# Starting a transformer's expert turns at the last beat of the attention stream

**Profile.** One profiled execution on the slowest core, in us unless ns is written; L12 is line 12 of the kernel. 1 busy time (PEld: TensorE's weight loads), 2 busy tenths in 40 slices (PEclk: granted clock), 3 DMA queues, 4 the chain that ended last, 5 costly groups with the idle time before them and its releaser, 6 DMA issues.

```text
span 2440.2 us, 28216 instructions
## 1 busy us (share of the span) xinstructions
PE 2181.5 (89%) x10484; PEld 1115.6 (46%) x10484; DVE 1099.9 (45%) x3081; ACT 703.5 (29%) x1241; POOL 306.3 (13%) x386
## 2 busy tenths in 40 slices
PE   6788999789999999999986888797999689998799
PEld 4222333356666656566563324233566233333455
DVE  2456666345554522322325676573112466664111
ACT  0025455411101011111101454454110145556111
POOL 0111211110000000000013222212000112121000
PEclk8689999989999999999986999898998799999899
DMA  5333322020010010100103221320201333231000
GB/s 144 104 112 117 115 87 79 31 87 1 1 48 1 11 38 1 52 1 1 38 1 103 93 93 64 102 73 19 72 1 47 103 109 114 65 117 34 5 20 20
DMA packets 135024, 141.51 MB, mean 58 GB/s; under 512 B 22451, under 2 KB 123839, under 8 KB 133727
## 3 DMA queue, kind: packets, MB, share of 16 engines
q1 hardware_dynamic: 134167, 139.11, 17.9%
q10 hardware_dynamic: 720, 0.59, 0.1%
HBM read 93.29 MB, written 45.29 MB: 57 GB/s over the span
## 4 chain that ended last, share of the span: by engine, by line
PE 74%; DVE 7%; issue 7%; DMA 6%; POOL 2%; ACT 2%; SPq 1%; ACTq 0%; POOLq 0%; DVEq 0%
PE ps L1983 17%; PE ps L1950 16%; PE ps L1794 6%; PE ps L1770 5%; PE ps L1779 5%; PE ps L1803 4%; DVE mx L1040 4%; PE ps L1957 3%; PE ps L1719 3%; PE ps L1693 2%; DMA q_parts<-arena 2%; PE ps L2099 1%; PE ps L1928 1%; PE ps L1637 1%; DMA arena<-arena 1%
## 5 line engine op out<-in xcount | busy, mean ns | idle before, releaser
L1040 DVE TENSOR_REDUCE mx<-ps 128x1 f32<-128x512 f32 x768 | 501.9, 683 | 288.1 <-PE ps L1770 285.2
L892 ACT ACTIVATE arena<-ps 128x512 f32<-128x512 f32 x768 | 429.6, 600 | 440.8 <-PE ps L1779 437.8
L1770 PE MATMUL ps<-arena 108*128 108x512 bf16 x768 | 309.0, 406 | 58.7 <-DVE mx L1040 39.2
L1779 PE MATMUL ps<-arena 111*128 111x512 bf16 x768 | 298.7, 395 | 20.8 <-DMA arena<-arena 12.0
L1983 PE MATMUL ps<-w_a,arena 128*128 128x288 f32 x1152 | 286.6, 409 | 0.0
L1950 PE MATMUL ps<-h2T,w_a 128*128 128x512 f32 x576 | 272.4, 616 | 2.8 <-ACT h2T L846 2.3
L1983 PEld LDWEIGHTS ps<-w_a,arena 128*128 128x128 f32 x1152 | 217.2, 190 | 67.0 <-issue 9.9
L951 ACT ACTIVATE arena<-ps,w_a 128x512 f32<-128x512 f32 x144 | 88.1, 688 | 470.8 <-PE ps L1957 470.8
L1794 PE MATMUL ps<-arena 128*32 128x512 f32 x1536 | 212.8, 627 | 2.1 <-ACT arena L892 2.1
L1259 DVE TENSOR_TENSOR tmp<-ps,w_a 128x288 f32<-128x288 f32 x64 | 29.3, 457 | 346.4 <-PE ps L1983 346.4
L1779 PEld LDWEIGHTS ps<-arena 111*128 111x128 bf16 x768 | 74.7, 99 | 234.6 <-ACT arena L892 116.9
(11 more groups left out here) (204 smaller groups left out, 2132.4 us busy)
## 6 DMA issues: line engine op xcount, KB each, us to landing
arena<-k_parts SPq DMA_DIRECT2D x48, 432.0 KB
arena<-q_parts SPq DMA_DIRECT2D x48, 432.0 KB
arena<-inverse_sums SPq DMA_DIRECT2D x48, 256.0 KB
q_parts<-arena SPq DMA_DIRECT2D x24, 384.0 KB, 2.8
k_parts<-arena SPq DMA_DIRECT2D x24, 384.0 KB, 3.2
q_parts<-arena SPq DMA_DIRECT2D x24, 256.0 KB, 3.2
k_parts<-arena SPq DMA_DIRECT2D x24, 256.0 KB, 3.4
arena<-in_L_w_mod SPq DMA_DIRECT2D x3, 1944.0 KB, 11.2
```

The source lines that it names most:

```text
L892: nc.scalar.activation(pT[:, step % 2, j * N:(j + 1) * N], ps[:, k % 3, :], ACT.Exp, scale=SCALE).then_inc(exp_done, 1)
L1040: v.tensor_reduce(m[:, t * G + j:t * G + j + 1], psM[:, k % 2, :], AX_X, ALU.max).then_inc(max_done, 1)
L1770: mmul(psM[:, k % 2, :], qT[n % RING][0:KM, j, t * P:(t + 1) * P], kT[n % RING][0:KM, j, :], start=True, stop=True).then_inc(max_mm, 1)
L1779: mmul(ps[:, k % 3, :], kT[n % RING][0:KS, j, kb * P:(kb + 1) * P], qT[n % RING][0:KS, j, :], start=True, stop=True).then_inc(s_mm, 1)
```

**Timings so far.**

- profiled execution: 2442.13 us, span 2440.2 us
- busy share: TensorE, VectorE, ScalarE, GpSimd: 89%, 45%, 29%, 13%
- mean granted TensorE clock, share of full: 0.934
- granted clock at 474 to 516, 1679 to 1717, 2249 to 2287 us: 0.70, 0.73, 0.73
- TensorE busy in these three stretches: 24.22 of 42, 20.14 of 38, 20.28 of 38 us
- first layer, from turn 0 to turn 1, and turn 1 to turn 2: 514.10 to 558.41 us, 558.41 to 599.97 us
- third layer, from turn 0 to turn 1, and turn 1 to turn 2: 2286.07 to 2325.23 us, 2325.23 to 2361.92 us
- turn 8: last output tile of turn 7 ends, first QR product: 849.59 us, 853.98 us

**Computes.**

```python
# x: (4, 512, 288), 16 heads of 18, hidden 1152
h = modulate(layernorm(x), shift, scale)
x = x + gate_msa * (softmax(q k^T) v @ w_proj + b_proj)
xn = modulate(layernorm(x), shift2, scale2)
# first layer
logits = xn @ w_gate                        # 4 experts
top, idx = top_k(logits, 2); g = softmax(top)
cw = sum(one_hot(idx) * g)                  # weight of each expert for each row
moe = sum_e cw[e] * (gelu(xn @ w1[e] + b1[e]) @ w2[e] + b2[e])
x = x + gate_mlp * moe
# behind the first layer: U = qr(P); x += (x U) (expm(A(cond)) - I) U^T
# second and third layer
x = x + gate_mlp * (gelu(xn @ w1 + b1) @ w2 + b2)
```

**Patch.** The program of TensorE no longer projects, transposes and gates the last batch between the stream and turn 0. The four projections stand in gaps 5 to 8 of turn 0, the three transposes in gaps 2 to 4 of turn 1, and the gate product in gap 6 of turn 1. VectorE and ScalarE are put in the same order: the last batch is normalised between output tiles of turn 0 and modulated in turn 1. The top two run in two parts, for batches 0 to 2 ahead of turn 0 and for batch 3 in turn 1, with scratch in the normalised rows' tile. Reflections move from turns 0 to 7 to turns 2 to 9, and series, QR and squarings are spread over turns 10 to 15 by a table. In all three layers turn 3 alone waits for the modulated rows of the last batch. The diff, cut:

```diff
+def rotation_work():
+    gaps = {}
+    for q in range(2, 10):
+        for i, s in enumerate((1, 3, 5, 7, 9, 10, 11)):
+            gaps[q, s] = ("reflection", HH_MLP + HH_TURN * (q - 2) + i)
+    for q in (10, 11):
+        for i, s in enumerate((1, 3, 5, 7, 9, 10)):
+            gaps[q, s] = ("series", 6 * (q - 10) + i)
+        for i, s in enumerate((0, 2, 4, 6, 8)):
+            gaps[q, s] = ("qr", 5 * (q - 10) + i)
+    for q in range(12, 16):
+        for i, s in enumerate((1, 3, 5, 7)):
+            gaps[q, s] = ("square", 4 * (q - 12) + i)
+        for i, s in enumerate((0, 2)):
+            gaps[q, s] = ("qr", 10 + 2 * (q - 12) + i)
+    return gaps
...
-        top = at(M_HID, 6 * NT * E * E)
+        top = xhat[:, :, :].rearrange("p t c -> p (t c)")
...
# ScalarE
-                rows_modulated(l, "T2", B - 1)
+            def gates_exp(part):
+                act.wait_ge(s_top_in, part + 1)
+                d = top[:, 0:(NT - TB if part == 0 else TB) * E]
+                nc.scalar.activation(d, d, ACT.Exp).then_inc(s_top_exp, 1)
...
+                        if e == 0 and b == 1 and k in (0, 1, 4):
+                            modulated(l, "T2", B - 1, (0, 1, 4).index(k))
+                        if l == 0 and e == 0 and b == 2 and k == 0:
+                            gates_exp(1)
...
-            act.wait_ge(s_top, TOP_STEPS)
...
# VectorE
+            def last_projected(l):
                 for t in range(TB):
                     gate_projected(l, B - 1, t)
                     new_row_sums(l, B - 1, t)
-                row_moments(NORM[l, "T2", B - 1])
-                for t in range(TB):
-                    normalise(l, "T2", B - 1, t)
-                if l == 0:
-                    keep_logits(B - 1)
+            def last_normalised(l, t):
+                if t == 0:
+                    row_moments(NORM[l, "T2", B - 1])
+                elif t < 3:
+                    for i in (0, 1) if t == 1 else (2, 3):
+                        normalise(l, "T2", B - 1, i)
...
-            top_two()
-            dve.wait_ge(s_lin, 16)
-            skew_norm(0)
+            top_two(0)
             for e in range(E):
                 dve.wait_ge(s_mlpw[e], 64)
                 for b in range(B):
...
+                    q = B * e + b
+                    if q == 0:
+                        last_projected(0)
+                    for gap in range(MH):
+                        in_gap(q, gap)
+                    if q == 1:
+                        keep_logits(B - 1)
+                        top_two(1)
+                        dve.wait_ge(s_lin, 16)
+                        skew_norm(0)
                     for t in range(TB):
-                        mlp_out(0, b + 4 * e, b, e, t)
-                        if e < 2 and t < 3:
-                            householder(j + 4 + t)
+                        mlp_out(0, q, b, e, t)
+                        if q == 0:
+                            last_normalised(0, t)
+                        in_gap(q, MH + t)
...
# TensorE
                 values(l, NG * B * TB - 1)
-                for t in range(TB):
-                    project(l, B - 1, t)
-                for c in range(NC3):
-                    rows_transposed(l, "T2", B - 1, c)
-                if l == 0:
-                    gate_product(B - 1)
...
                 if e == 0:
-                    for c in range(NC3):
-                        wait_read(pe, l, "T2", B - 1, c)
                     pe.wait_ge(o_raw, 16 * (l + 1))
                     pe.wait_ge(max_done, 256 * (l + 1))
-                    if l == 0:
-                        pe.wait_ge(s_lin, 16)
-                        pe.wait_ge(gate_read.sem, gate_read.at(B, 0))
...
+                for b in range(B):
+                    if e == 0 and b == B - 1:
+                        for c in range(NC3):
+                            wait_read(pe, l, "T2", B - 1, c)
+                    mlp_turn(l, e, b)
...
+                    if e == 0 and b == 0 and k >= 5:
+                        project(l, B - 1, k - 5)
+                    if e == 0 and b == 1 and k in (2, 3, 4):
+                        rows_transposed(l, "T2", B - 1, k - 2)
+                    if l == 0 and q == 1 and k == 6:
+                        gate_product(B - 1)
+                    if l == 0:
+                        in_gap(q, k)
```

More of the change, by code:

```diff
@@ L82 @@
 I_BS = I_WS + 2 * NC3 * 512 * 4
+def rotation_work():
[14 more added lines that the diff above has]
+    return gaps
+GAPS = rotation_work()
 class Signal:
@@ L957, in _ @@
             attention(0)
-            act.wait_ge(s_top_in, 1)
-            nc.scalar.activation(top[:, 0:NT * E], top[:, 0:NT * E], ACT.Exp).then_inc(s_top_exp, 1)
-            act.wait_ge(s_top, TOP_STEPS)
+            gates_exp(0)
             for e in range(E):
@@ L1292, in mods, with top_two @@
                     dve.wait_ge(s_mod, 9 * l + 9)
-            def top_two():
-                count = [0]
+            def top_two(part):
+                t0, nt = ((0, NT - TB), (NT - TB, TB))[part]
+                count = [TOP_STEPS * part]
                 def step(ins):
@@ L1301, in step @@
                     dve.wait_ge(s_top, count[0])
-                lg = logits[:, :, :]
-                d = top[:, 0:NT * E].rearrange("p (t e) -> p t e", e=E)
-                big = NT * E * E
+                lg = logits[:, t0:t0 + nt, :]
+                d = top[:, 0:nt * E].rearrange("p (t e) -> p t e", e=E)
+                big = nt * E * E
                 ge = top[:, big:2 * big].rearrange("p (t e f) -> p t e f", e=E, f=E)
                 gt = top[:, 2 * big:3 * big].rearrange("p (t e f) -> p t e f", e=E, f=E)
[L1308 to L1312, removed]
+                one = top[:, 3 * big:3 * big + nt]
+                inv_s = top[:, 3 * big + nt:3 * big + 2 * nt]
+                rank = top[:, 4 * big:4 * big + nt * E].rearrange("p (t e) -> p t e", e=E)
+                dve.wait_ge(gate_read.sem, gate_read.at(B - 1 + part, 0))
+                m = NORM[0, "T2", B - 1]
+                dve.wait_ge(ln_T.sem, ln_T.at(m + part, 0))
                 step(v.tensor_reduce(one, lg, AX_X, ALU.max))
-                step(v.tensor_tensor(d, lg, one.unsqueeze(2).to_broadcast([P, NT, E]), ALU.subtract))
+                step(v.tensor_tensor(d, lg, one.unsqueeze(2).to_broadcast([P, nt, E]), ALU.subtract))
                 dve.sem_inc(s_top_in, 1)
-                other = lg.unsqueeze(2).to_broadcast([P, NT, E, E])
-                own = lg.unsqueeze(3).to_broadcast([P, NT, E, E])
+                other = lg.unsqueeze(2).to_broadcast([P, nt, E, E])
+                own = lg.unsqueeze(3).to_broadcast([P, nt, E, E])
                 step(v.tensor_tensor(ge, other, own, ALU.is_ge))
@@ L1322, in top_two @@
                 step(v.tensor_tensor(ge_f, ge_f, gt_f, ALU.subtract))
-                step(v.tensor_tensor(ge_f, ge_f, before[:, :].unsqueeze(1).to_broadcast([P, NT, E * E]), ALU.mult))
+                step(v.tensor_tensor(ge_f, ge_f, before[:, :].unsqueeze(1).to_broadcast([P, nt, E * E]), ALU.mult))
                 step(v.tensor_tensor(ge_f, ge_f, gt_f, ALU.add))
                 step(v.tensor_reduce(rank, ge, AX_X, ALU.add))
-                dve.wait_ge(s_top_exp, 1)
+                dve.wait_ge(s_top_exp, part + 1)
                 step(v.scalar_tensor_tensor(out=rank, in0=rank, scalar=1.5, in1=d, op0=ALU.is_lt, op1=ALU.mult))
@@ L1329, in top_two @@
                 step(v.reciprocal(inv_s, one))
-                step(v.tensor_tensor(cw[:, :, :], rank, inv_s.unsqueeze(2).to_broadcast([P, NT, E]), ALU.mult))
-                assert count[0] == TOP_STEPS, count
+                step(v.tensor_tensor(cw[:, t0:t0 + nt, :], rank, inv_s.unsqueeze(2).to_broadcast([P, nt, E]), ALU.mult))
+                assert count[0] == TOP_STEPS * (part + 1), count
             def s(i):
@@ L1407, in reflection_end, with in_gap @@
                 v.tensor_tensor(s(7), v_c[:, 0, j + 1:j + 2], rows_below[:, j + 1:j + 2], ALU.mult).then_inc(hh_upd.sem, 1)
+            def in_gap(q, gap):
+                what, i = GAPS.get((q, gap), (None, 0))
+                if what == "reflection":
+                    householder(i)
+                elif what == "series":
+                    series_term(i)
+                elif what == "square":
+                    squaring(i)
+                elif what == "qr":
+                    qr_stage(i)
             def householder(j):
@@ L1589, in _ @@
             dve.wait_ge(s_mlpw[WSET[1]], 64)
-            dve.wait_ge(x1_ready, 2 * NT)
+            last_projected(1)
             for b in range(B):
@@ L1593, in _ @@
                     mlp_out(1, b + ITER0[1], b, 0, t)
+                    if b == 0:
+                        last_normalised(1, t)
             dve.wait_ge(x2_ready.sem, x2_ready.at(ITER0[2], 0))
@@ L1599, in _ @@
             dve.wait_ge(s_mlpw[WSET[2]], 64)
-            dve.wait_ge(x1_ready, 3 * NT)
+            last_projected(2)
             for b in range(B):
```

(19 more changed lines are left out.)

**After the run.** The kernel now needs 2.8% less time.

The kernel took 2359.85 us (median of 4 runs, 2356.01 to 2362.25) against 2432.09 us before. The ratio is 0.9719 with a 95% interval of 0.97 to 0.9738, a gain of 72 us by the medians.

The account below looks back on a forecast made before the run. TensorE was taken to bound the kernel inside expert turns, but not ahead of each layer's first. Gains of 60, 7 and most of 4.4 us, less 2 for crowding, made about 69 us: 2363 us, range 2351 to 2384.

Parts of the forecast that it names:

- the projection, due about 14 us into turn 0: At the sixth gap of turn 0, the last batch's projection would find the heads ready, about 14 us in.
- the excess of the first turns: First expert turn of each layer: ran 2.7 or 2.5 us over the next; most would come back, 7 us.
- wait term of 60 us: Ahead of each layer's first turn: the path loses 21.9 us in the first layer, 19.0 in each other.
- stall at the start of turn 8: First layer, turn 8: the 4.4 us until the first QR product should mostly go, with reflections now ahead.
- crowding turns 10 and 11: First layer's turns 10 and 11: a cost of 2 us set against the gains.
- The strongest way to a slower kernel: Turns 10 to 15: 46 small steps each make TensorE wait about 1.9 us, adding 87 us; slower had chance 0.03.

**Why the prediction was right.**

It gave 2363 us with a range of 2351 to 2384; 2359.85 was measured.

**The main cause: TensorE no longer idles at the end of each attention stream.** Before, it waited there 17.0 us in the first layer (36.87 us from the last value sums to the first expert product, less 10.08 of projection, 3.92 of transposes and 5.90 of gate product) and 16.6 us in each of the others, 50 us in all, for the denominators' round trip by DMA and for the normalisation. TensorE's timeline of before shows both waits (start us, us, engine, line, operation, tiles, shapes; in brackets the idle time ahead and what ended it: the division of the heads, the normalised rows, the modulated rows):

```profile
487.55 10.06 PE L1803 MATMUL ps<-w_proj,arena 128*128 128x288 f32 x32 [10.36 <-POOL arena L700]
502.87 1.94 PE L1668 MATMUL ps<-eye,xhat 128*128 128x128 f32 x8 [5.26 <-DVE xhat L1004]
...
507.75 5.88 PE L1818 MATMUL ps<-w_gate,h2T 128*128 128x4 f32 x24 [0.99 <-ACT h2T L846]
```

Now turn 0 of batch 0 begins 0.76 us behind the last sums and covers both. With nothing but the first of these waits put back, in the changed kernel with every step in its new gap, the time rose by 34 us, to 2394.11. With all work of the stream's end in its old order and only the reflections, series, QR and squarings in their new gaps, the kernel took 2424.58 us: by the ratios to the kernel before, about 63 of the 72 us hang on the order at the stream's end. The wait for the normalisation was not put back by itself. The prediction said that the wait would vanish from the path and that the projection, due about 14 us into turn 0, would find the heads ready; it stands 14.8 us in, without a wait.

**The sum by layers held, though not each of its terms.** Forecast were 27 us for the first layer (21.9 of wait, 2.7 of the first turn, 4.4 less 2 of later turns) and 21.5 for each of the others. The traces show 24.9, 22.3 and 22.4. With the new order in the two later layers alone the kernel took 2384.82 us, 44 us less by the ratio.

**The size of the clock's part was hidden in another term.** The prediction named 7 us, the excess of the first turns. But its wait term of 60 us was the whole stretch from the copy of the last sums to the first expert product, less the stretch's work at the price that earlier batches have inside attention; so it held the slower work of these stretches too. TensorE's idle time was 50 us of it. Before, the windows of these stretches showed a granted clock of 0.70 to 0.73; turn 0, which now holds the projection, shows 1.00 (us, busy time and instructions of PE, PEld, DVE, ACT and POOL, granted clock, DMA share, GB/s):

```profile
464.90:509.60 44.70, 44.70 (x159) 27.52 (x160) 13.16 (x38) 6.94 (x11) 5.66 (x7) 1.00 0.35 117
```

Projection and transposes of a layer took 14 us there and take 10.1 in the gaps, the gate product 5.90 against 3.93, and the first turns ran 2.4 to 2.75 us over. That is 8.7 us in the first layer and 6.5 in each of the others, 22 in all, of which turn 1 of the first layer loses 2.6 again. The kernel before with TensorE kept busy by idle products in the same waits took 2417.57 us, 11 us less by the ratio (95% interval 7 to 16), 14 by its trace: no step of another engine gets shorter there, only TensorE's work runs at a higher clock. That bears out 14 of the 19 us; the rest is read from rows alone. With 50.2 us of wait, 21.7 less 2.6 of clock and 2.7 of QR waits, less 2.3 that the new starts wait (three times 0.76), the sum is 69.7 us, where the traces have 69.6. The Trainium skill's "TensorE: Matmul & The Clock Gate", Part 1, says that the throttled state is the default and activity releases it; the granted clock of 0.67 over the first layer's wait in the kernel that had this wait put back, and of 1.00 over the wait filled with idle products, agree. In turn 1 of the first layer the clock fell while TensorE was busy; the last section tells of it.

**Two steps on the later turns missed, and by luck they cancelled.** The prediction took 4.4 us from the chain of waits as a stall at the start of turn 8 that would mostly go, and set 2 us against it for crowding turns 10 and 11. TensorE's own waits there were only 2.3 us and 0.6 more for a later QR product; the rest of the 4.4 us had hidden products of TensorE beside it, which that chain does not show as it runs over VectorE. And the crowded turns cost nothing beyond their work: 46.30 us busy of 46.3 in each. Over all turns 0.2 us of such waits are left, so 2.7 us of waits went, where 2.4 was forecast. The kernel before with only the reflections, series, QR and squarings moved to their later turns was 5.6 us faster (2 to 10), 3.3 in the turns of its trace.

**The strongest way to a slower kernel, 46 steps each waiting 1.9 us for VectorE, did not happen:** in all expert turns of the first layer TensorE waited for such a step once, 0.2 us. In the turns of the kernel before it had waited for two, 2.3 and 0.6 us.

**What to carry to other kernels.**

Where a stream ends in a long chain of small steps over DMA and other engines, begin the next stage with a part that does not need the last piece, and put that piece's work in its gaps; the gain is the bound engine's idle time plus the slower clock behind it (here 50 and 19 us), not the length of the chain. Price the stretch as wait, work, and work at a lower clock, each from its own rows, or the clock hides in the wait. A chain that runs over another engine can overstate the stall of the bound engine (here 4.4 against 2.3 us): look at the bound engine's own waits too.

**What the runs showed that was not expected.**

In turn 1 of the first layer TensorE was busy, but for 0.2 us, and the granted clock still fell. Windows of the changed kernel (us, busy time and instructions of PE, PEld, DVE, ACT and POOL, granted clock, DMA share, GB/s):

```profile
520.00:527.90 7.90, 7.72 (x50) 3.65 (x49) 0.00 (x0) 2.49 (x4) 0.00 (x0) 1.00 0.00 0
527.90:537.30 9.40, 9.40 (x38) 5.53 (x37) 1.87 (x9) 0.01 (x1) 0.00 (x0) 0.64 0.00 0
537.30:555.00 17.70, 17.70 (x73) 13.87 (x74) 6.02 (x17) 3.91 (x6) 0.00 (x0) 1.00 0.01 1
```

From 527.91 us it ran the gate product, 24 matmuls of four columns. The four hidden products behind it took 3.71 us where such a group takes 1.9, at a granted clock of 0.50, which is 1.2 GHz. Turn 1 lost 2.6 us by it (45.32 us, less 36.7 of a plain turn, 2.09 of transposes and 3.93 of gate product). In the changed kernel with the wait for the heads put back ahead of turn 0 the same stretch showed 0.78 and turn 1 was 1.5 us shorter, so the loss varies. The trace of before has it too: behind the three gate products inside the first layer's attention stream, at 314.92 to 318.90, 402.59 to 406.50 and 470.02 to 474.00 us, the granted clock was 0.50, 0.56 and 0.65 with TensorE busy throughout. Turn 1 of the third layer, which has the transposes but no gate product, showed 1.00 from 2243.30 to 2282.00 us in the changed kernel. So the fall came behind each of these gate products, though TensorE was busy; no run took the gate product away, and the cause stays open.

A load that the profile of before does not show in its chain stood close by. In the three kernels that kept the first layer's old order (idle products in the waits, the new order in the later layers alone, the moved steps alone), the rotation's constants, queued behind the weights of the next expert, came last ahead of turn 0. With the idle products they landed at 496.24 us, 13.75 us after the last row tile was added at 482.49, and TensorE waited 3.2 us for them; in the two others it waited 0.7 and 1.1 us. In the trace of before that tile was ready at 498.97 us, and the load, issued at 502.54 us, landed 9.4 us later, 1.7 us ahead of the gate product's end at 513.65. A faster clock alone would have met this load, as the idle products did. The change moved VectorE's wait for it to turn 1 and TensorE's to a product behind the first expert's turns, and it shows at neither.
